# A gated cross-attention layer with a top-2 expert layer: tokens routed in three groups, and the first expert tile placed directly behind the last attention step

**Profiler page.** One profiled execution on the slowest core, in us unless ns is written; L12 is line 12 of the kernel. 1 busy time (PEld: TensorE's weight loads), 2 busy tenths in 40 slices (PEclk: granted clock), 3 DMA queues, 4 the chain that ended last, 5 costly groups with the idle time before them and its releaser, 6 DMA issues.

```text
span 379.3 us, 8274 instructions
## 1 busy us (share of the span) xinstructions
PE 334.5 (88%) x2322; PEld 249.7 (66%) x2323; DVE 210.5 (55%) x564; ACT 172.5 (45%) x345; POOL 192.7 (51%) x257
## 2 busy tenths in 40 slices
PE   4999999999897988398997599999999999999930
PEld 4888889888786777355564366666666666666620
DVE  2978677667989494347685044444444444444410
ACT  2257778776775354325343044334444443334410
POOL 7538867876586887412777323333333333333330
PEclk9999999999999585589999599999999999999995
DMA  6804344433343355312564433333333333333236
GB/s 180 277 1 120 106 142 122 125 111 128 98 126 103 123 157 162 115 44 42 135 187 129 72 43 57 56 56 56 56 56 56 56 53 55 50 56 53 27 35 227
DMA packets 30326, 36.52 MB, mean 96 GB/s; under 512 B 4311, under 2 KB 25150, under 8 KB 30270
## 3 DMA queue, kind: packets, MB, share of 16 engines
q1 hardware_dynamic: 22440, 26.41, 23.4%
q0 software_dynamic: 7152, 9.38, 14.9%
q10 hardware_dynamic: 709, 0.42, 0.4%
HBM read 23.40 MB, written 14.90 MB: 101 GB/s over the span
## 4 chain that ended last, share of the span: by engine, by line
PE 58%; POOL 15%; DVE 8%; DMA 7%; issue 7%; ACT 2%; POOLq 0%; DVEq 0%; SPq 0%; ACTq 0%
PE score_banks L946 12%; PE score_banks L952 11%; PE score_banks L948 11%; POOL sorted_rows L490 7%; DMA accumulator<-probsT,ids 4%; PE bank L919 4%; PE bank L971 3%; PE bank L883 3%; PE bank L794 3%; PE bank L898 2%; PE score_banks L935 2%; POOL low_area L509 2%; POOL rows L484 1%; PE bank L871 1%; POOL rstd L480 1%
## 5 line engine op out<-in xcount | busy, mean ns | idle before, releaser
L499 POOL DMA_INDIRECT accumulator<-probsT,ids x39 | 61.0, 1564 | 123.9 <-ACT probsT L734 116.9
L952 PE MATMUL score_banks<-wh_sb,small_area 128*128 x312 | 73.5, 337 | 0.1
L1328 DVE TENSOR_TENSOR small_area<-bank,hTh 128x512 bf16<-128x512 f32 x39 | 26.9, 691 | 84.0 <-ACT hTh L725 84.0
L946 PE MATMUL score_banks<-wh_sb,xTh 128*128 x156 | 57.4, 450 | 1.6 <-DVE small_area L1316 1.5
L948 PE MATMUL score_banks<-low_area,xTh 128*128 x156 | 48.3, 392 | 0.0
L952 PEld LDWEIGHTS score_banks<-wh_sb,small_area 128*128 128x128 bf16 x312 | 30.8, 99 | 21.9 <-issue 1.4
L919 PE MATMUL bank<-vblock,probsT 128*128 128x34 f32 (+1 forms) x320 | 44.4, 281 | 0.2
L919 PEld LDWEIGHTS bank<-vblock,probsT 128*128 128x128 f32 x320 | 42.5, 204 | 2.6 <-issue 0.7
L734 ACT ACTIVATE probsT<-score_banks,weight 128x256 f32<-128x256 f32 x39 | 18.5, 473 | 52.5 <-DVE ids L1312 31.1
L490 POOL DMA_INDIRECT sorted_rows<-rows,slot x32 | 32.6, 1018 | 12.7 <-issue 8.1
L722 ACT ACTIVATE wqo_sb<-score_banks 128x512 f32<-128x512 f32 x39 | 23.3, 597 | 33.7 <-PE score_banks L952 33.7
(11 more groups left out here) (167 smaller groups left out, 566.5 us busy)
## 6 DMA issues: line engine op xcount, KB each, us to landing
w_piece<-in_L_ffn_W_dram SPq DMA_DIRECT2D x48, 256.0 KB, 2.7
probs<-sorted_rows SPq DMA_DIRECT2D x39, 130.0 KB, 2.1
accumulator<-x_kept SPq DMA_DIRECT2D x16, 128.0 KB, 1.7
rows<-in_x_dram SPq DMA_DIRECT2D x7, 256.0 KB, 6.1
sorted_rows<-w_piece SPq DMA_DIRECT2D x9, 130.0 KB, 2.7
accumulator<-probsT,ids POOLq DMA_INDIRECT x39, 3.7
sorted_rows<-rows,slot POOLq DMA_INDIRECT x32, 3.0
rows<-in_x_dram SPq DMA_DIRECT2D x2, 128.0 KB, 4.0
```

What stands on the lines that cost most here:

```text
L499: pool.indirect_dma_start(out=acc, out_offset=bass.IndirectOffsetOnAxis(ap=ids[:, j:j + 1].bitcast(U32), axis=0), in_=y_sb[j % 2], in_offs ...
L946: pe.matmul(psum, high[:, k, :], wh_sb[:, bass.ds(e, 1), c, n:n + width], start=k == 0, stop=False)
L952: ins = pe.matmul(psum, low[:, k, :], wh_upper[:, bass.ds(e, 1), c, n:n + width, 1], start=False, stop=k == chunks - 1)
L1328: dve.tensor_tensor(hTl.rearrange("p k n -> p (k n)"), hT_psum, hTh.rearrange("p k n -> p (k n)").bitcast(F32), ALU.subtract).then_inc(hTl ...
```

**Old kernel.**

| what | value |
|---|---|
| median of three runs | 381.11 us |
| the profiled execution, and its span | 381.14 us, 379.3 us |
| TensorE busy, share of the span | 334.5 us, 88% |
| VectorE, ScalarE, GpSimd busy | 210.5, 172.5, 192.7 us |
| 50 to 80 us (attention): TensorE, VectorE, ScalarE, GpSimd busy of 30 us | 29.75, 21.20, 22.99, 22.83 us; granted clock 1.00 |
| 130 to 150 us: TensorE busy of 20 us | 18.33 us; granted clock 0.67 |
| 150 to 170 us: TensorE busy of 20 us | 12.71 us; granted clock 0.65 |
| 210 to 220 us: TensorE busy of 10 us | 7.37 us; granted clock 0.57 |
| 280 to 340 us (expert tiles): TensorE busy of 60 us | 60.00 us; granted clock 1.00 |
| last attention step with scores (step 15): VectorE's maximum starts | 132.32 us |
| the copy of the accumulator to the output issued | 370.80 us |

**Computes.**

```python
x = x + tanh(g_xattn) * attention(layernorm(x), ctx, ctx)     # softmax over 77 keys, 16 heads, projections with biases
n = layernorm(x)
logits = n @ Wg                                               # 8 experts
top_vals, top_idx = top_k(logits, 2); probs = softmax(top_vals)
for e in range(8):
    out += (silu(n @ W1[e]) * (n @ W2[e])) @ W3[e] * weight_of(e)    # zero where e was not chosen
x = x + tanh(g_ffn) * out
```

**Change tried.** Tokens are routed in three groups of 6, 5 and 5 tiles instead of two of 8, so that by the same formula (READY) 5 and 15 expert tiles can be formed after the first and the second group. Expert tile 0 stands behind attention step 16 instead of 17; its rows are transposed inside step 16, and what steps 17 and 18 still had to do on TensorE and ScalarE is put inside expert tiles 0 and 2. The weight pieces are loaded from step 1 on, four a step through step 9 and two a step in steps 10 to 15, over six buffers instead of three (three of them lent by the last expert's low area); in a step VectorE splits the first piece and GpSimd the others. The two best experts come from VectorE's max and max_index for one tile a step instead of a chain of compares over a group; the ranks over tiles are summed by TensorE in PSUM instead of by a scan on VectorE. GpSimd scatters one tile a step from step 10 to expert tile 2, and two an expert tile afterwards. The loops over steps 6 to 9 and over expert tiles 10 to 17 are written out. The diff, cut to its core:

```diff
@@ -72,34 +72,47 @@
     CAPACITY = T + P
     XS_ROWS = E * CAPACITY + P
     NT = T * TOPK // P + E - 1
-    GROUPS = ((0, TT // 2), (TT // 2, TT))
+    GROUPS = ((0, 6), (6, 11), (11, TT))
     NG = len(GROUPS)
     NGT = max(b - a for a, b in GROUPS)
 
     READY = [-(-(b * P * TOPK - E * (P - 1)) // P) for _, b in GROUPS[:-1]] + [NT]
...
-    LOOP_A = (6, 10)
-    LOOP_E = ((NT - 1 - (NT - 1 - 10) // 2 * 2, NT - 1),)
-    SCHEDULE = ([("A", t) for t in range(LOOP_A[0])] + [("loop A",) + LOOP_A] + [("A", t) for t in range(LOOP_A[1], TT + 2)]
-                + [("E", 0), ("A", TT + 2), ("A", TT + 3), ("top", 1, 0), ("E", 1), ("top", 1, 1), ("weights", 1), ("E", 2), ("ranks", 1), ("slots", 1, 0), ("slots", 1, 1), ("E", 3),
-                 ("E", 4), ("tables", 1, 0), ("E", 5), ("tables", 1, 1), ("E", 6), ("tables", 1, 2)]
-                + [("E", j) for j in range(7, LOOP_E[0][0])] + [("loop E",) + r for r in LOOP_E]
+    LOOP_E = (18, NT - 1)
+    SCHEDULE = ([("A", t) for t in range(TT + 1)]
+                + [("E", 0), ("A", TT + 1), ("tables", 1, 0), ("E", 1), ("tables", 1, 1), ("E", 2), ("A", TT + 2), ("A", TT + 3),
+                   ("tables", 1, 2), ("E", 3), ("choose", 2), ("E", 4), ("place", 2), ("weights", 2),
+                   ("E", 5), ("tables", 2, 0), ("E", 6), ("tables", 2, 1), ("E", 7), ("tables", 2, 2)]
+                + [("E", j) for j in range(8, LOOP_E[0])] + [("loop E",) + LOOP_E]
                 + [("E", NT - 1), ("E", NT)])
-    SPLIT = (2, 2 + 2 * E)
     PIECE = 512
     PIECES = 3 * DK * HID // PIECE
+    SLOTS = 6
+    OWN_SLOTS = 3
+    PIECE_STEPS = [1] * 4 + [2] * 4 + [3] * 4 + [4] * 4 + [5] * 4 + [6] * 4 + [7] * 4 + [8] * 4 + [9] * 4 + [
+        10] * 2 + [11] * 2 + [12] * 2 + [13] * 2 + [14] * 2 + [15] * 2
+    SLOT_OF = [n % SLOTS if n < (E - 2) * PIECES else n % OWN_SLOTS for n in range(E * PIECES)]
+    TURN_OF = [SLOT_OF[:n].count(SLOT_OF[n]) for n in range(E * PIECES)]
+    PIECES_OF = [[n for n, s in enumerate(PIECE_STEPS) if s == t] for t in range(TT + 4)]
 
     AHEAD = list(SCHEDULE)
+    AHEAD.remove(("A", TT + 1))
+    AHEAD.insert(AHEAD.index(("A", TT)) + 1, ("A", TT + 1))
     AHEAD.remove(("A", TT + 2))
-    AHEAD.insert(AHEAD.index(("A", TT + 1)) + 1, ("A", TT + 2))
-
-
-    BEHIND_MAX = {11: [("top", 0, 0)], 13: [("slots", 0, 0)], 15: [("tables", 0, 0)]}
-    BEHIND_SUB = {11: [("top", 0, 1)], 13: [("slots", 0, 1), ("weights", 0)], 15: [("tables", 0, 1)], 16: [("tables", 0, 2)]}
-
-    SCATTERS = {13: (0, 1), 14: (0, 2), 15: (0, 1), 16: (1, 2), 17: (1, 0)}
-    RANK_EXPERT_STEP = 2
-    RANK_STEP = 12
+    AHEAD.insert(AHEAD.index(("E", 0)) + 1, ("A", TT + 2))
+
+
+    BEHIND_MAX = {10: [("place", 0)], 15: [("place", 1)]}
+    BEHIND_SUB = {9: [("choose", 0)], 10: [("weights", 0)], 11: [("tables", 0, 0)], 12: [("tables", 0, 1)], 13: [("tables", 0, 2)],
+                  14: [("choose", 1)], 15: [("weights", 1)]}
+
+    ROUTE_ROWS = {10: 0, 15: 1}
+    SCATTERS_A = {10: 1, 11: 1, 12: 1, 13: 1, 14: 1, 15: 1, 16: 1, 17: 1}
+    SCATTERS_E = {0: 1, 1: 1, 2: 1}
+    LAST_IN_ATTENTION = {TT + 1: 0, TT + 2: 2}
+    RANK_EXPERT_STEP = 4
+    RANK_STEPS = {10: 0, 15: 1}
+    assert len(PIECE_STEPS) == E * PIECES
     assert HID == PIECE and PIECES == 6 and HK * D == 2 * PIECE
...
@@ -502,12 +519,11 @@
 
             def split_low(t):
 
-                e = (t - SPLIT[0]) // 2
-                for k in (1, 2):
-                    at = t % 2 * 3 + k
-                    pool.wait_ge(w_high_ready[k], t - SPLIT[0] + 1)
-                    pool.tensor_tensor(wl_sb[:, e, at, :], w_piece[:, k, :], wh_sb[:, e, at, :].bitcast(F32),
-                                       ALU.subtract).then_inc(w_low_ready[k], 1)
+                for n in PIECES_OF[t][1:]:
+                    e, at, slot_no = n // PIECES, n % PIECES, SLOT_OF[n]
+                    pool.wait_ge(w_high_ready, n + 1)
+                    pool.tensor_tensor(wl_sb[:, e, at, :], w_piece[slot_no], wh_sb[:, e, at, :].bitcast(F32),
+                                       ALU.subtract).then_inc(w_low_ready[slot_no], 1)
...
                             scale_x(t + 2)
-                        if SPLIT[0] <= t < TT:
-                            split_low(t)
-                    if what == "A" and t == min(SCATTERS):
-                        route_rows(0)
-                    scatter_some(SCATTERS.get(t, (0, 0))[1] if what == "A" else 2)
+                        split_low(t)
+                        if t in ROUTE_ROWS:
+                            route_rows(ROUTE_ROWS[t])
+                    scatter_some(SCATTERS_A.get(t, 0) if what == "A" else SCATTERS_E.get(t, 2))
                     if what in ("E", "loop E") and t >= 1:
                         if t == 1:
                             pool.wait_ge(acc_written, 16 * (TT + 1))
                         add_rows(t - 1)
-                if (what, *at) == ("slots", 1, 1):
-                    route_rows(1)
+                if (what, *at) == ("weights", NG - 1):
+                    route_rows(NG - 1)
             assert not to_scatter
 
...
@@ -594,19 +606,18 @@
                 row = t % B * S + t // B * P
                 sp.dma_start(acc[row:row + P, :], x1_kept[:, t % 2, :]).then_inc(acc_written, 16)
 
-            for step in range(*SPLIT):
-                e, half = (step - SPLIT[0]) // 2, step % 2
-                for k in range(3):
-                    n = (step - SPLIT[0]) * 3 + k
-                    if k == 2 and step >= 3:
-                        store_x1(step - 3)
-                    if n >= 3:
-                        sp.wait_ge(w_low_ready[k], n // 3)
-                    w, c = (w1, w2, w3)[(half * 3 + k) // 2], (half * 3 + k) % 2
+            for step in range(TT):
+                for n in PIECES_OF[step]:
+                    if n == PIECES_OF[step][-1] and step >= 4:
+                        store_x1(step - 4)
+                    e, at, slot_no = n // PIECES, n % PIECES, SLOT_OF[n]
+                    if TURN_OF[n] > 0:
+                        sp.wait_ge(w_low_ready[slot_no], TURN_OF[n])
+                    w, c = (w1, w2, w3)[at // 2], at % 2
                     rows_of = w.shape[1] // 2
-                    sp.dma_start(w_piece[:, k, :].rearrange("p (k n) -> p k n", n=w.shape[2]),
+                    sp.dma_start(w_piece[slot_no].rearrange("p (k n) -> p k n", n=w.shape[2]),
                                  w[e, c * rows_of:(c + 1) * rows_of, :].rearrange("(k p) n -> p k n", p=P)
-                                 ).then_inc(w_piece_loaded[k], 16)
...
+
+
+            store_x1(TT - 4)
+            store_x1(TT - 3)
             sp.wait_ge(tables_ready, 1)
             sp.wait_ge(rows_scattered[0], 16 * TOPK * (GROUPS[0][1] - GROUPS[0][0]))
+            load(0, 0)
             sp.wait_ge(probsT_in_psum, 3 * TT)
...
             store_x1(TT - 1)
             sp.wait_ge(pad_ready, 2)
             sp.wait_ge(acc_written, 16 * TT)
             sp.dma_start(acc[T:T + P, :], pad_rows[:, 0:D]).then_inc(acc_written, 16)
             sp.dma_start(xs[E * CAPACITY:XS_ROWS, :], pad_rows).then_inc(padding_written, 16)
-            for j in range(2, READY[0]):
+            full = READY[NG - 2]
+            for j in range(2, full):
+                if j in READY:
+                    g = READY.index(j) + 1
+                    sp.wait_ge(tables_ready, g + 1)
+                    sp.wait_ge(rows_scattered[g], 16 * TOPK * (GROUPS[g][1] - GROUPS[g][0]))
                 load(j, j % 2)
 
-                if j == READY[0] - 3:
+                if j == full - 3:
                     sp.wait_ge(counts_ready, 1)
-                if j >= READY[0] - 3:
-                    for e in range((j - READY[0] + 3) * 3, min((j - READY[0] + 4) * 3, E)):
+                if j >= full - 3:
+                    for e in range((j - full + 3) * 3, min((j - full + 4) * 3, E)):
                         n = sp.value_load(counts_i[0:1, e:e + 1], min_val=0, max_val=T)
                         sp.dma_start(xs[bass.ds(n + e * CAPACITY, P), :], pad_rows).then_inc(padding_written, 16)
-            sp.wait_ge(tables_ready, 2)
+            sp.wait_ge(tables_ready, NG)
             sp.wait_ge(padding_written, 16 * (E + 1))
-            sp.wait_ge(rows_scattered[1], 16 * TOPK * (GROUPS[1][1] - GROUPS[1][0]))
-            first = READY[0] + READY[0] % 2
-            for j in range(READY[0], first):
+            sp.wait_ge(rows_scattered[NG - 1], 16 * TOPK * (GROUPS[-1][1] - GROUPS[-1][0]))
+            for j in range(full, LOOP_E[0]):
                 load(j, j % 2)
-            run_steps(sp, load, first, NT - 1)
+            run_steps(sp, load, LOOP_E[0], NT - 1)
             load(NT - 1, (NT - 1) % 2)
             sp.wait_ge(y_added, 16 * NT)
...
                     evacuate_group(t, other, 1)
-                if middle(t, *SPLIT):
-                    round_weights(t, pair - 1, parity, 1)
+                for n in PIECES_OF[t][2:3]:
+                    round_weights(n)
...
```

(181 more changed lines are left out.)

161 lines of the change are left out of this document (64 added, 97 removed).

**Predicted.** TensorE was taken to bound both stages, so gains come only where it waits or runs at a lowered clock: 381 - 2 (late steps less early price) - 9.5 (hand-over) - 8 (tile 9) = 361.5 us; predicted 361, 352 to 370 eight times in ten.

**Effect.** Faster: a run takes 3.5% less time than it did.

The changed kernel takes 367.85 us (median of four runs, 364.86 to 369.38). The kernel before has a fourth run beside the three above (381.11, 380.29, 395.11 and 393.34 us). The two runs of before that stay are 380.29 and 381.11 us, and the ratio of the means is 0.9653 (95% interval 0.9547 to 0.9759): faster, by some 13 us. The profiled execution took 368.11 us with a span of 366.2 us, against 379.3 us.

The account below looks back on a forecast made before the run.

Parts of the forecast that it names:

- Late attention steps, 6 us saved: Attention steps 9.18 us each in steps 10 to 14, expected about 8 us with shorter chains; some 6 us saved over six steps.
- A price of 4 us in the first nine steps: Early attention: GpSimd's third split of 1.25 us and one more ScalarE rounding cost 0.4 us a step, 4 us over nine.
- The hand-over, a gap of 11.5 us that goes, less 2 us for the drain: Attention to experts: with tile 0 behind step 16, 11.5 us go, less 2 us for the drain inside tiles 0 and 2.
- The reason given for that gap, waits for scattered rows: Of 21.1 us from step 16's first transposes to tile 0's products, all but about 9.5 is step 17 awaiting scattered rows.
- Tile 9's wait, 9 us less 1 us for new waits: Expert tile 9's wait for the second group's rows and its lowered clock, 9 us, go; 1 us left for new waits.
- Nothing at the end: End of the kernel, after the expert tiles: the prediction's sum has no term there.

**Why the prediction was right in direction and short in size.**

The main cause of the measured gain is that the last tokens' rows are no longer missing when they are first needed. Before, expert tile 9 was the first to need the second group of tokens: TensorE waited for its rows, tile 9 followed tile 8 after 12.68 us, and took 6.25 us itself (granted clock 0.57 from 210 to 220 us). In the changed kernel both distances are 4.79 us, and from tile 3 to tile 10 the expert stage is 8.4 us shorter, of 13.1 us that the two profiled spans differ by. With the last group needed at expert tile 9 again instead of tile 15, and all the rest of the change in place, the kernel took 384.55 us, 1.0049 of the kernel before. That kernel lost more than this one term, since it scattered its last eight tiles from expert tile 5 on, against tile 3 before: tile 0 to tile 9 took 13.3 us longer than in the change. So it shows that late rows can use up the whole gain, not that the rest of the change gains nothing.

The forecast was 361 us, 20 us below before; the change took 367.85 us, 13.3 us below. Step by step:

- *Late attention steps, 6 us saved: right.* From step 10 to step 15 the steps fell from 9.18 to 7.69 us, 7.4 us in all over five steps. With three weight pieces a step early and four in steps 13 to 15, so more of the weight work in these steps, they took 9.27 us each. So the weight work taken out of them is enough to account for the saving; what the shorter routing chains gave by themselves, no run shows.
- *A price of 4 us in the first nine steps, since GpSimd would be nearly full in each: right in size by luck, wrong in mechanism.* Step 10 came 4.75 us later, but the ordinary steps with four pieces take 7.26 us, no more than those with three. Nearly all of the price sits in two single steps. In step 3 GpSimd, with splits since step 1 and its first scaling work, hands over its rows late; TensorE waits 1.81 us for them, and behind that, at a granted clock of 0.52 from 42 to 45 us, four products take 1.95 us that take 1.10 us with three pieces a step. In step 9 VectorE's choice of the first group's experts takes 3.5 us beside GpSimd's splits, and TensorE waits 1.66 us for it. With three pieces a step these two steps were 3.0 and 1.2 us shorter. TensorE's two waits in the changed kernel:

```profile
39.25 0.44 PE L945 MATMUL bank<-ident,rows 128*128 128x128 f32 x2 [1.81 <-POOL rows L499]
...
89.28 0.20 PE L837 MATMUL score_banks<-sel,before_b 128*128 128x48 bf16 x1 [1.66 <-DVE sel L1240]
```

- *The hand-over, a gap of 11.5 us that goes, less 2 us for the drain, that is for what attention still has to do inside the first expert tiles: this step failed, in the 2 us.* The gap went: from step 15 to tile 0's first products 16.78 us pass instead of 28.71 us, 11.9 us less. But from tile 0 to tile 3 it takes 23.36 us instead of 17.13 us, so the drain cost 6.2 us, and 5.7 us of the 9.5 us were left. The prediction priced the drain as work on TensorE. Most of it was a place in a queue: the load of tile 2's rows stands behind the store of attention's last rows and the padding writes that wait for the store to land, and so cannot go before attention has ended. TensorE waited 4.61 us for tile 2. With that one load moved ahead of the store, tile 0 to tile 3 took 17.95 us and the kernel 362.7 us, 5.2 us less than the change. The price of the place varies: in the kernel that scatters the last tiles one at a time, which has the same hand-over, the store landed in 1.8 us instead of 4.3 us, TensorE waited 2.56 us, and step 15 to tile 3 took 9.0 us less than before, nearly the forecast. With tile 0 put back behind step 17 the kernel took 368.37 us, and step 15 to tile 3 took 39.79 us, 0.4 us less than in the change's trace and 2.9 us more than in that of the one-at-a-time kernel.
- *The reason given for that gap, waits for scattered rows, was misread.* The long wait of step 17 was for rows that GpSimd normalised between its scatters:

```profile
156.19 0.69 PE L907 MATMUL bank<-ident,rows 128*128 128x128 f32 x2 [4.83 <-POOL rows L484]
```

In the changed kernel TensorE waits 0.67 and 0.24 us for such rows, and with tile 0 behind step 17 it waits 0.68 and 2.07 us. That fits scatters spread one tile a step; no run changed their number a step in attention alone.

- *Tile 9's wait, 9 us less 1 us for new waits: right.* From tile 3 to tile 10 the changed kernel is 8.4 us shorter.
- *Nothing at the end: missed.* The additions into the accumulator fell behind while GpSimd scattered two tiles an expert tile (7 us from one addition to the next, against 4.79 us a tile), and the last one started 5.97 us after TensorE's last products ended, instead of 2.32 us. The kernel before scattered two at a time too, but its additions caught up while TensorE waited at tile 9; in the kernel where the last group is needed at tile 9 again, the lag is 2.46 us. So removing that wait uncovered the chain of additions. Scattered one at a time, the last addition started 2.48 us after TensorE's end and the kernel took 365.82 us; that difference of 2 us is within the spread of the runs. Scattering two at a time does not always leave a lag: it was 2.51 us in the kernel with three weight pieces a step, whose additions came 4.59 us apart instead of 4.76 us. Why they did is open.

Against the forecast, the spans thus lack 3.8 us at the hand-over (9.5 forecast, 5.7 found) and 3.7 us at the end, while tile 9 gives 0.4 us and the attention steps up to step 15 give 0.7 us more than thought. That is 6.4 us, as much as 361.5 and 367.85 us differ. The sum closes on one execution of each kernel, and the hand-over's share of it changes with the landing of one store. A kernel with both the early load and the scatter of one tile at a time was not built.

**What to carry to other kernels.**

When a stage is started earlier, follow its second and third tile as well: what stands ahead of their loads in the issuing queue may belong to the stage that has not ended yet, and then the start moves and part of the stage does not. When a bottleneck is relieved, look for the serial chain that was just hidden by it, here additions that start 4.4 to 5.2 us apart beside expert tiles of 4.79 us. Deferred work is best spread so that each piece fits beside one of them; what falls behind there may show only at the end, and not in every execution.

**What the runs showed that was not expected.**

Two of VectorE's small operations took much longer beside GpSimd's splits. In step 9 of the changed kernel, a comparison of 128x96 elements took 1.29 us and the addition behind it 1.16 us while GpSimd split three pieces; in step 14, behind the end of GpSimd's one split, a comparison of 128x80 took 0.24 us:

```profile
85.32 3.75 POOL L525 TENSOR_TENSOR low_area<-low_area,wh_sb 128x512 bf16<-128x512 f32 x3
...
86.65 1.29 DVE L1238 TENSOR_TENSOR onehot<-chosen,expert_no 128x96 f32<-128x96 f32 x1
87.98 1.16 DVE L1240 TENSOR_TENSOR sel<-onehot 128x48 bf16<-128x48 f32 x1
...
127.06 0.24 DVE L1238 TENSOR_TENSOR onehot<-chosen,expert_no 128x80 f32<-128x80 f32 x1
```

The Trainium skill says (SBUF — State Buffer, sections SBUF: two separate sides and Who interferes with whom) that a VectorE instruction with two SBUF inputs contends with a GpSimd instruction that reads SBUF, and that the one that comes second is blocked for the whole of the first. The trace agrees: each of the two VectorE instructions with two SBUF inputs takes about as long as one split, 1.29 and 1.16 us beside 1.25 us (3.75 / 3). No run took the splits out of that step alone.

The chain of additions has hardly any slack. In the changed kernel one addition starts 4.4 to 5.2 us after the other from 225 us on, most of them behind the landing of the one before, while an expert tile takes 4.79 us; on average they are 4.76 us apart.

The granted clock in the first steps varies between executions. Over 10 to 30 us it was 1.00 in the changed kernel, and 0.74, 0.76 and 0.74 in the profiled executions with tile 2 loaded early, with the groups of 6, 2 and 8, and with one scattered tile at a time; in these three step 10 came at 95.58, 96.49 and 95.44 us instead of 91.17. None of those edits changes what these steps do, so single traces are compared above from step 10 on; only the kernel with three weight pieces a step, whose clock was 1.00 there too, is compared in its first steps. What made the clock differ was not tried.
